# Feed-forward in 32 tiles of 128 tokens, h on token rows and then turned, squares as row sums, its weights made ternary in attention's last step

## The chip, the cores and the metric

One core of a Trainium2 chip runs the whole program. The metric is the device time of one execution in microseconds (us). Engines are called PE (TensorE; its weight loads appear as PEld), DVE (VectorE), ACT (ScalarE), POOL (GpSimd) and SP (SyncE, which here only issues DMAs). They run side by side, each through its own list in order, and meet at semaphores.

## What is computed

Two layers over 4096 tokens of width 256: attention, a feed-forward with ternary weights, a state-space layer, and a mixture of experts. The change touches the end of attention and the feed-forward. Cut to that part, the reference is:

```python
def _ternary_linear(x, w):
    alpha = jnp.mean(jnp.abs(w))
    w_t = jnp.sign(w) * (jnp.abs(w) > 0.5 * alpha).astype(w.dtype)
    w_q = w + jax.lax.stop_gradient(w_t - w)
    rms = jnp.sqrt(jnp.sum(x * x, axis=-1, keepdims=True)) / jnp.sqrt(d)
    return jnp.einsum('bsd,fd->bsf', x / (rms + EPS), w_q)

x = x + attention(layernorm(x))              # ends with  out @ out_w + out_b
n = layernorm(x)
h = jax.nn.gelu(_ternary_linear(n, w_up), approximate=False)     # 256 -> 1024
x = x + _ternary_linear(h, w_down)                               # 1024 -> 256
x = x + state_space(layernorm(x)); x = x + experts(layernorm(x))
```

## The kernel before

The program is a row of phases with a barrier between them: `phase_qkv`, `phase_attention`, `phase_ffn`, `phase_ssm`, `phase_moe`. Each engine's list in a phase is written out by hand; nothing reorders it. `g.x` holds all 4096 tokens in SBUF as 32 tiles of 128 token rows. Precise products are made from a high and a low part of an operand (fp32r): ACT copies the high part, DVE subtracts to get the low part, and PE multiplies both.

Attention runs 17 steps of 20 rounds. Step i makes the maxima of head pair i on DVE and the probabilities of pair i-1 on ACT. In the last step (i = 16) there are no maxima left: DVE has only `reciprocals` and `normalise` of the last heads, POOL masks with `drop_future_keys`, ACT does the exponentials, PE the scores, `times_v` and `sums`. SP's list ends there with `load_mrow`.

The feed-forward works in 8 chunks of 512 tokens. `phase_ffn` first loads `out_w`, `out_b` and the two weights (SP, L938 to L943), with `up32` and `dn32` lying in the tile `ffn_h`. For chunk 0 it turns the attention output (`turn_attention`, on `att_st`, a copy made by DMA), projects it, normalises and turns it again (`th`, `tl`). Then DVE makes the weights ternary (L1057 to L1070), with one product on PE (L1208) for the means. Then a loop over chunks, with the front of chunk b+1 woven into the back of chunk b:

- PE: `up_product` (L1153, L1154): weights stand still, 512 tokens of `th` and `tl` move, so h comes out with the 1024 features on partitions. `down_product` (L1162, L1163) takes `hh` and `hl` as they are. `sums_of_squares` (L1170) sums over partitions.
- ACT: `gelu` (L1086) from PSUM to `ffn_h`, `high` (L1090) from `ffn_h` to `ffn_hh`, the square roots (L1109, L1110, L1119).
- DVE: `low` (L981) from `ffn_h` and `ffn_hh` to `ffn_hl`, the projection's sum into x (L1002), statistics (L1010, L1018), the normal form (L1030), `tl` (L1035), and the output sum into x (L1049).
- POOL: squares of h (L962) and their sum over eight tiles (L965), one after another, and `out_b` added to x (L954).

PE may not start the next chunk's projection before the output sums of the last, and `sums_of_squares` waits for POOL's whole list of 15 operations. The eight PSUM banks hold `ps_t` (2), `ps_y` (2), `ps_u` (2), `ps_r` (1), with one left.

Of the kernel before, what the change touches and what calls it, by code (L numbers as in the profile page):

```python
# [7 lines left out]
F32 = mybir.dt.float32  # L8
# [7 lines left out]
P = 128  # L16
# [3 lines left out]
CT = 512  # L20
# [52 lines left out]


# [376 lines left out]

def ring_of_maxima():

    ring = []
    for i in range(PAIRS + 1):
        for r in range(ROUNDS):
# [9 lines left out]
            if r == 16 and i < PAIRS:  # L466
                ring.append(("turned", 2 * i))
            if r == 18 and i:
                ring.append(("sums", 2 * i - 2))
# [21 lines left out]
def phase_attention(nc, top, g):  # L491


    with ExitStack() as ctx:
# [14 lines left out]
        ones = sb("att_ones", [1, CT])  # L509
        onesr = sb("att_onesr", [1, 1, CT], FR)  # L510
        ps_m = pb("ps_m", [P, BANKS, CT])
        ps_s = pb("ps_s", [P, BANKS_OF_SCORES, CT])
        ps_o = pb("ps_o", [P, CT])
        FINAL = SEQ // P * SELW

        init = sem("att_init")
        ones_r = sem("att_ones_r")
# [17 lines left out]
        fin_used = sem("fin_used")  # L535

# [39 lines left out]
        with nc.Block() as block:  # L576
            @block.sync
            def _(sp):
                for side in range(2):
                    load_stacks(sp, 0, side)  # L580
                sp.wait_ge(ones_r, 1 + START)
                for u in range(SETS):
                    for at in range(0, P, HALF):
                        for r in (at + STACK, at + STACK + 1):
                            sp.dma_start(k_st[u][r:r + 1, :].bitcast(F32).rearrange("o (c t) -> o c t", t=CT),
                                         onesr[0:1, :, :].bitcast(F32).broadcast_to([1, SEQ // CT, CT]))\
                              .then_inc(ones_in, 16)
                for i in range(PAIRS):
# [3 lines left out]
                    for side in range(2):  # L592
                        load_mrow(sp, i, side)
                for side in range(2):
                    sp.wait_ge(mrow_in[side], PAIRS * 32 + START)

# [32 lines left out]
            def _(dve):  # L629
                dve.memset(ones[:, :], 1.0).then_inc(own, 1)  # L630
                dve.memset(maxes[:, :, :, :], -3e38).then_inc(own, 1)
                dve.wait_ge(own, 2 + START)
                dve.tensor_copy(onesr[:, 0, :], ones[:, :]).then_inc(ones_r, 1)
# [41 lines left out]

                def step(i):
# [73 lines left out]
            def _(pe):  # L750
# [3 lines left out]
                def bank_is_free(entry):  # L754
                    if PLACE[entry] >= BANKS:
# [5 lines left out]
                        elif kind == "turned":  # L761
                            pe.wait_ge(m_lo, n + 1 + START)
                        else:
                            pe.wait_ge(fin_used, n + 1 + START)
# [56 lines left out]
                def step(i):  # L821
                    now, before, old = i < PAIRS, 0 < i, 1 < i
                    for r in range(ROUNDS):
# [13 lines left out]
                        if r == 16 and now:  # L837
                            turn(i, 0)
                        if r == 18 and before:
# [9 lines left out]
FF = 1024  # L849
KF = FF // P  # L850


def phase_ffn(nc, top, g):


    with ExitStack() as ctx:
# [3 lines left out]
        ow32 = sb("ow32", [P, KD, D])  # L860
        owh = sb("owh", [P, KD, D], FR)
        owl = sb("owl", [P, KD, D], FR)
        ob = sb("ob", [P, D])

        hf = sb("ffn_h", [P, KF, CT])
        raw = hf[:, :, :].rearrange("p k n -> p (k n)")
        up32 = raw[:, 0:KD * FF].rearrange("p (k n) -> p k n", n=FF)
        dn32 = raw[:, KD * FF:KD * FF + KF * D].rearrange("p (k n) -> p k n", n=D)
        up = sb("up_ternary", [P, KD, FF], FR)
        dn = sb("dn_ternary", [P, KF, D], FR)  # L870
        absum = sb("absum", [P, 2])
        alpha = sb("alpha", [P, 2])
        alpha_neg = sb("alpha_neg", [P, 2])
        att_st = sb("att_st", [P, TPC, D])
        ones = sb("ffn_ones", [P, P])
        stats = sb("ffn_stats", [P, TPC, 6])
        mv = sb("ffn_mv", [P, TPC, 2])
        sd = sb("ffn_sd", [P, TPC])
        xn = sb("ffn_xn", [P, TPC, D])
        sv = sb("ffn_sv", [P, TPC])  # L880
        rr = sb("ffn_rr", [P, TPC])
        ath = sb("ffn_ath", [P, KD, CT], FR)
        atl = sb("ffn_atl", [P, KD, CT], FR)
        hrms = sb("ffn_hrms", [P, TPC])
        hrr = sb("ffn_hrr", [P, TPC])
        th = sb("ffn_th", [P, KD, CT], FR)
        tl = sb("ffn_tl", [P, KD, CT], FR)
        hh = sb("ffn_hh", [P, KF, CT], FR)
        hl = sb("ffn_hl", [P, KF, CT], FR)
        below = g.v[:, 0:KD * FF // D, :].rearrange("p t n -> p (t n)")  # L890
        ps_t = pb("ffn_ps_t", [P, KD, CT])
        ps_y = pb("ffn_ps_y", [P, TPC, D])
        ps_u = pb("ffn_ps_u", [P, 2, CT])
        ps_r = pb("ffn_ps_r", [P, CT])

        ow_in = sem("ow_in")
        w_in = sem("ffn_w_in")
        setup = sem("ffn_setup")
        ones_ready = sem("ffn_ones_ready")
        ow_hi = sem("ow_hi")  # L900
        ow_lo = sem("ow_lo")
        al_ps = sem("alpha_ps")
        own_front = sem("ffn_own_front")
        own_back = sem("ffn_own_back")
# [1369 lines left out]
```

## Time and profile before

| | |
|---|---|
| three runs | 2620.78, 2635.20, 2635.19 us; median 2635.19 |
| the profiled execution | 2621.94 us; its span 2620.2 us |
| PE busy over the span | 2295.3 us (88%) |
| DVE, ACT, POOL busy | 1829.6 (70%), 1452.3 (55%), 725.4 us (28%) |
| end of attention, by DVE's last instruction | 990.34 us |
| feed-forward | 990.34 to 1279.81 us: 289.5 us |
| state-space layer, then experts from | 1281.1, then 1632.6 us |
| granted TensorE clock | 0.89 in a chunk of the feed-forward, 0.99 in the experts |

All times inside the execution count from the start of its span. The page gives busy time of whole engines and the chain that ended last. Because barriers part the phases, a phase's length is read from its border instructions in the timeline, and what a chunk costs from a table of windows.

### The profile page before, as it was taken

Reading aid. Unit: us, or ns where it says so; the run is one execution under the profiler, and the core shown is the slowest. Engines: PE = TensorE matmul, PEld = TensorE weight load, DVE = VectorE, ACT = ScalarE, POOL = GpSimd, SP = SyncE. Lnnn points to the kernel's source line nnn. Section 1 sums busy time; section 2 is a strip of 40 time slices with the busy share of each in tenths; the row PEclk is TensorE's granted clock in tenths of the full one; section 3 lists DMA queues with packets and bytes.
Section 4 is the critical chain, followed back from the end, with each engine's and each line's share of the span. In section 5 each row is a group of like instructions: output and inputs, shape, how many; then the busy total and the mean of one; then the engine's idle time right before and its main releaser. Section 6 shows DMA issues by size and latency. Waiting matters only on the chain. (4 is left out here: it accounts for less than half of the span.)

```text
span 2620.2 us, 48098 instructions
## 1 busy us (share of the span) xinstructions
PE 2295.3 (88%) x15160; PEld 1660.0 (63%) x15160; DVE 1829.6 (70%) x4161; ACT 1452.3 (55%) x3292; POOL 725.4 (28%) x895
## 2 busy tenths in 40 slices
PE   5789999999999994777538785999999999999997
PEld 5643333333334333766428275888899999999997
DVE  5589989988898934777544745433377787787775
ACT  3418877877787882444311101332267777777775
POOL 0001111111111112777540842774012222222112
PEclk9859999999999996888769885999999999999999
DMA  4552123113112101000020014122357667666764
GB/s 161 185 69 29 26 34 42 26 26 50 26 26 36 16 2 63 16 16 9 7 32 0 0 71 142 33 96 82 77 169 211 196 198 214 204 190 210 210 189 109
DMA packets 156637, 229.07 MB, mean 87 GB/s; under 512 B 25744, under 2 KB 94368, under 8 KB 153312
## 3 DMA queue, kind: packets, MB, share of 16 engines
q1 hardware_dynamic: 135936, 204.62, 28.3%
q0 software_dynamic: 16352, 18.69, 4.0%
q10 hardware_dynamic: 4224, 4.19, 0.5%
q8 instruction: 66, 1.08, 0.2%
q14 instruction: 59, 0.48, 0.1%
HBM read 166.47 MB, written 49.95 MB: 83 GB/s over the span
## 5 line engine op out<-in xcount | busy, mean ns | idle before, releaser
L714 ACT ACTIVATE probs<-ps_s 128x512 f32<-128x512 f32 (+3 forms) x1240 | 578.5, 535 | 164.2 <-PE ps_s L791 157.1
L648 DVE TENSOR_REDUCE maxes<-ps_m 128x1 f32<-128x512 f32 x768 | 481.5, 682 | 0.0
L772 PE MATMUL ps_m<-k_stack,q_stack 48*128 48x512 f32 (+3 forms) x1280 | 449.8, 443 | 22.8 <-DMA k_stack<-q_k_hi 18.6
L791 PE MATMUL ps_s<-q_stack,k_stack 50*128 50x512 f32 (+3 forms) x1240 | 412.0, 422 | 28.1 <-ACT probs L714 19.4
L791 PEld LDWEIGHTS ps_s<-q_stack,k_stack 50*128 50x128 f32 x1240 | 201.1, 188 | 351.4 <-ACT probs L714 328.3
L806 PE MATMUL ps_o<-probs,v_stack 128*32 128x512 f32 (+3 forms) x2560 | 326.9, 550 | 12.8 <-ACT o_sb L722 9.9
L2087 ACT ACTIVATE moe_silu<-ex_ps_g 128x256 f32<-128x256 f32 (+3 forms) x376 | 157.5, 419 | 293.8 <-PE ex_ps_u L145 195.4
L619 POOL TENSOR_SCALAR_AFFINE_SELECT probs<-probs 128x128 f32<-128x128 f32 (+1 forms) x320 | 115.5, 361 | 728.3 <-ACT probs L714 728.3
L644 DVE CUSTOM_DVE_ANT_0 max_out<-ps_m,const 128x512 f32<-128x512 f32 (+3 forms) x512 | 237.8, 487 | 54.4 <-PE ps_m L772 43.3
L143 PE MATMUL ex_ps_y<-moe_dnh,moe_hh 128*128 128x256 f32 (+1 forms) x880 | 271.5, 309 | 0.0
L2034 DVE TENSOR_TENSOR moe_h<-moe_silu,ex_ps_u 128x256 f32<-128x256 f32 (+1 forms) x329 | 153.4, 466 | 159.2 <-ACT moe_silu L2087 157.1
L772 PEld LDWEIGHTS ps_m<-k_stack,q_stack 48*128 48x128 f32 x1280 | 217.1, 194 | 57.4 <-DVE maxes L648 23.3
L144 PE MATMUL ex_ps_y<-moe_dnl,moe_hh 128*128 128x256 f32 (+1 forms) x880 | 248.5, 282 | 0.0
L145 PE MATMUL ex_ps_y<-moe_dnh,moe_hl 128*128 128x256 f32 (+1 forms) x880 | 248.0, 282 | 0.0
L2005 POOL DMA_INDIRECT out<-moe_y,moe_token x78 | 123.2, 1579 | 446.0 <-ACT moe_y L2061 261.6
L143 PE MATMUL ex_ps_g<-moe_xth,moe_uph 128*128 128x256 f32 (+3 forms) x752 | 227.1, 302 | 2.4 <-DVE moe_xtl L2020 2.4
L144 PE MATMUL ex_ps_g<-moe_xtl,moe_uph 128*128 128x256 f32 (+3 forms) x752 | 227.0, 302 | 0.0
L145 PE MATMUL ex_ps_g<-moe_xth,moe_upl 128*128 128x256 f32 (+3 forms) x752 | 226.9, 302 | 0.0
L145 PE MATMUL ex_ps_u<-moe_xth,moe_upl 128*128 128x256 f32 (+1 forms) x658 | 198.4, 301 | 0.0
L144 PE MATMUL ex_ps_u<-moe_xtl,moe_uph 128*128 128x256 f32 (+1 forms) x658 | 198.3, 301 | 0.0
L143 PE MATMUL ex_ps_u<-moe_xth,moe_uph 128*128 128x256 f32 (+1 forms) x658 | 198.3, 301 | 0.0
L1645 DVE TENSOR_TENSOR moe_upl<-moe_up,moe_uph 128x512 fp32r<-128x512 f32 (+1 forms) x312 | 188.9, 648 | 1.6
(240 smaller groups left out, 5023.9 us busy)
## 6 DMA issues: line engine op xcount, KB each, us to landing
moe_up<-in_w_up SPq DMA_DIRECT2D x80, 768.0 KB, 6.5
moe_up<-in_w_up SPq DMA_DIRECT2D x40, 512.0 KB, 6.5
moe_dn<-in_w_down SPq DMA_DIRECT2D x40, 512.0 KB, 3.8
moe_dn<-in_w_down SPq DMA_DIRECT2D x40, 384.0 KB, 3.2
slots_in<-moe_zero SPq DMA_DIRECT2D x39, 256.0 KB, 2.1
moe_rows<-slots_in SPq DMA_DIRECT2D x39, 256.0 KB, 5.7
q_k_hi<-qkh SPq DMA_DIRECT2D x8, 1024.0 KB, 4.2
q_k_lo<-qkl SPq DMA_DIRECT2D x8, 1024.0 KB, 6.4
```

The costliest lines, as they stand in the source:

```text
L143: pe.matmul(out, wh, xh, start=start, stop=False)
L144: pe.matmul(out, wh, xl, start=False, stop=False)
L145: return pe.matmul(out, wl, xh, start=False, stop=stop)
L644: dve.tensor_tensor_reduce(max_out[:, nth % 2, 0:w], scored, g.const[:, C_MASK + CT - w:C_MASK + CT], 1.0, -3e38, ALU.add, ALU.max, out).t ...
L648: dve.reduce_max(out, scored, AX.X).then_inc(max_used, 1)
L714: act.activation(probs[:, n % (3 * TPC), q0:], bank_of_score(n)[:, q0:], ACT.Exp, scale=SCALE)\
L772: pe.matmul(bank(("max", i * PT + x))[:, 0:w], q_st[u][at:at + STACK, t * P:(t + 1) * P], k_st[u][at:at + STACK, c * CT:c * CT + w], start ...
L791: pe.matmul(bank_of_score(n)[:, q0:], k_st[u][at:at + SCORED, kt * P:(kt + 1) * P], q_st[u][at:at + SCORED, c * CT + q0:(c + 1) * CT], sta ...
L806: mm = pe.matmul(ps_o[rows, q0:], v_st[(2 * p + side) % 4][:, kt, :], probs[:, (p * PT + x) % (3 * TPC), q0:], start=kt == 0, stop=kt == c ...
L1645: eng.tensor_tensor(self.upl[:, n, :, 0:c], self.up32[:, n, :, 0:c], self.uph[:, n, :, 0:c].bitcast(F32), ALU.subtract).then_inc(self.up_l ...
L2034: dve.tensor_tensor(h32[0:fw(m), n % 2, 0:nt], silu[0:fw(m), n % 2, 0:nt], ups, ALU.mult)\
L2087: act.activation(silu[0:fw(m), n % 2, 0:nt], ps_g[0:fw(m), n % 2, 0:nt], ACT.Silu)\
```

## The change

The feed-forward is rewritten, and its loop is written out for all chunks. It walks 32 tiles of 128 tokens, in slots s. In slot s PE does `up_product(s)`, `turn_h(s-1)` and `down_product(s-4)`; four slots make one block of 512 tokens, and the block's work of the front stands in fixed slots j = s mod 4: `turn_attention` at j = 0, `turn_normal` and half a `project` at j = 2, the other half at j = 3.

- In `up_product` the tokens stand still and the weights move, so h comes out with 128 tokens on partitions and 1024 features in a row. After Gelu, `turn_h` turns it with eight transposes on PE into `ffn_ps_h`; `high` and `low` read that PSUM tile.
- The squares are one operation on DVE per tile (`tensor_tensor_reduce`, a row sum), and POOL has no work left in the phase. The sums over partitions on PE go away.
- The attention output is turned straight from `g.att`; the copy by DMA goes away.
- Weights, `out_w` and `out_b` are loaded into `g.v` in attention's last step, once the last head's v is staged. DVE sums their magnitudes, makes them ternary and adds `out_b` to all of x in that step, from round 4 of its list; PE makes the means at the end of round 12.
- h has 3 buffers, `hh` and `hl` have 4, `th` and `tl` two; PSUM holds `ps_t`, `ps_u`, `ps_h`, `ps_y` with 2 banks each, and `ps_y` is a ring of half projections and down products.

```diff
@@ module
+LAG = 4
+SLOTS = TILES + LAG + 1
@@ phase_attention, SP, behind its last load_mrow
+                sp.wait_ge(v_in, HEADS + START)
+                for dst, src in ((g.up32, g.up_t.rearrange("(k p) n -> p k n", p=P)),
+                                 (g.dn32, g.down_t.rearrange("(k p) n -> p k n", p=P)),
+                                 (g.ow32, g.out_w.rearrange("(k p) n -> p k n", p=P)),
+                                 (g.ob, g.out_b.rearrange("(o n) -> o n", o=1).broadcast_to([P, D]))):
+                    sp.dma_start(dst, src).then_inc(w_in, 16)
@@ phase_attention, DVE
+                        if i == PAIRS and r == 4:
+                            weights_absum()
+                            weights_to_ternary()
+                            output_bias()
@@ phase_attention, PE
+                        if r == WEIGHTS_SCALED and i == PAIRS:
+                            pe.wait_ge(absummed, 3 + START)
+                            bank_is_free(("alpha", 0))
+                            pe.matmul(bank(("alpha", 0))[:, 0:2], all_ones[:, :], absum[:, :], start=True, stop=True)\
+                              .then_inc(al_ps, 1)
@@ phase_ffn, PE
-                        pe.matmul(ps_u[:, m % 2, :], up[:, k, w], th[:, k, :], start=k == 0, stop=False)
-                        last = pe.matmul(ps_u[:, m % 2, :], up[:, k, w], tl[:, k, :], start=False, stop=k == KD - 1)
...
+                            pe.matmul(ps_u[:, half, :], th[:, b % 2, k, cols], up[:, k, w], start=k == 0, stop=False)
+                            last = pe.matmul(ps_u[:, half, :], tl[:, b % 2, k, cols], up[:, k, w], start=False,
+                                             stop=k == KD - 1)
...
+                def turn_h(t):
+                    for half in range(2):
+                        pe.wait_ge(h_ready, 2 * t + half + 1 + START)
+                        if t:
+                            pe.wait_ge(h_lo, 2 * (t - 1) + half + 1 + START)
+                        for m in range(4):
+                            c = half * CT + m * P
+                            last = pe.transpose(ps_h[:, half, m * P:(m + 1) * P], hf[:, t % OF_H, c:c + P], ident)
+                        last.then_inc(ht_ps, 1)
...
+                for s in range(SLOTS):
+                    b, j = s // TPC, s % TPC
+                    if tile(s):
+                        up_product(s)
+                    if j >= 2 and there(b + 2):
+                        project(b + 2, j - 2)
+                    if tile(s - 1):
+                        turn_h(s - 1)
+                    if j == 0 and there(b + 2):
+                        turn_attention(b + 2)
+                    if j == 2 and there(b + 1):
+                        turn_normal(b + 1)
+                    if tile(s - LAG):
+                        down_product(s - LAG)
@@ phase_ffn, POOL and DVE
-                        pool.tensor_tensor(hf[:, m, :], hf[:, m, :], hf[:, m, :], ALU.mult).then_inc(h_sq, 1)
...
+                    dve.tensor_tensor_reduce(squared[:, t % 2, :], hf[:, t % OF_H, :], hf[:, t % OF_H, :], 1.0, 0.0,
+                                             ALU.mult, ALU.add, ssq[:, b % 2, j:j + 1]).then_inc(h_sq, 1)
@@ phase_ffn, ACT, behind a slot's two gelu and two high
+                    if j == 0:
+                        if there(b + 2):
+                            attention_high(b + 2)
+                        if there(b - 1):
+                            h_deviation(b - 1)
+                        if there(b + 1):
+                            deviation(b + 1)
```

On DVE, before, the setup of the weights stands in the feed-forward behind the low part of chunk 1's attention output (`ffn_atl`) and ahead of the loop:

```order
L986 TENSOR_TENSOR ffn_atl<-ffn_ps_t,ffn_ath 128x1024 [waits at_hi]
L1057 TENSOR_REDUCE absum<-ffn_h 128x1 [waits ffn_w_in]
L1058 TENSOR_REDUCE absum<-ffn_h 128x1
L1061 TENSOR_SCALAR alpha<-ffn_ps_r 128x2 [waits alpha_ps]
L1063 TENSOR_SCALAR alpha_neg<-alpha 128x2 [waits ffn_setup]
L1068 TENSOR_SCALAR v<-ffn_h,alpha_neg 128x2048 [waits ffn_setup]
L1070 SCALAR_TENSOR_TENSOR up_ternary<-ffn_h,alpha,v 128x2048 [waits ffn_setup]
```

In the changed kernel it stands on DVE in attention's last step, between the sums of the third last head and those of the last two (`rden`, `att`), with the eight additions of `out_b` (L721) behind it:

```order
L692 TENSOR_TENSOR att<-ps_m,rden 128x16x16 [waits att_dve_own]
L700 TENSOR_REDUCE absum<-v 128x1 [waits ffn_w_in]
L700 TENSOR_REDUCE absum<-v 128x1
L705 TENSOR_SCALAR alpha<-ps_m 128x2 [waits alpha_ps]
L708 TENSOR_SCALAR alpha_neg<-alpha 128x2 [waits alpha_read]
L712 TENSOR_SCALAR v<-v,alpha_neg 128x2048 [waits alpha_read]
L714 SCALAR_TENSOR_TENSOR up_ternary<-v,alpha 128x2048 [waits ffn_compared]
L712 TENSOR_SCALAR v<-v,alpha_neg 128x2048 [waits ffn_compared]
L714 SCALAR_TENSOR_TENSOR dn_ternary<-v,alpha 128x2048 [waits ffn_compared]
L721 TENSOR_TENSOR x<-x,v 128x1024 [waits ffn_compared]
L721 TENSOR_TENSOR x<-x,v 128x1024 x7
L686 RECIPROCAL rden<-ps_m 128x16 [waits fin_used,fin_ps]
```

So the whole setup has moved from ahead of the first up product to the end of the phase before, and the sums of the last two heads now stand behind it.

On DVE in the loop, before, the normal form of the next chunk follows its statistics, and `tl` and `ffn_atl` follow at once:

```order
L1018 BN_AGGR ffn_mv<-ffn_stats 128x2 [waits ffn_own_front]
L1018 BN_AGGR ffn_mv<-ffn_stats 128x2 x3
L1023 ISA
L1024 SCALAR_TENSOR_TENSOR ffn_rr<-ffn_sd,ffn_sv 128x4 [waits ffn_sd_ready]
L131 REGISTER_ALU
L1027 RECIPROCAL ffn_rr<-ffn_rr 128x4 [waits ffn_own_front]
L1030 TENSOR_SCALAR ffn_xn<-x,ffn_mv,ffn_rr 128x256 [waits ffn_rr_ready]
L1030 TENSOR_SCALAR ffn_xn<-x,ffn_mv,ffn_rr 128x256 x3
L1035 TENSOR_TENSOR ffn_tl<-ffn_ps_t,ffn_th 128x1024 [waits ffn_xt_hi]
```

In the changed kernel the same stretch (slots j = 0 and j = 1 of a block, on DVE) has a tile's output sum (L1237), its low parts (L1209) and the squares of a tile (L1221) between the inverse deviation and the normal form (L1203):

```order
L1165 TENSOR_TENSOR ffn_atl<-ffn_ps_t,ffn_ath 128x1024 [waits at_hi]
L1228 TENSOR_SCALAR ffn_hrr<-ffn_hrms 128x4 [waits hrms_ready]
L1230 RECIPROCAL ffn_hrr<-ffn_hrr 128x4 [waits ffn_dve_own]
L1194 SCALAR_TENSOR_TENSOR ffn_rr<-ffn_sd,ffn_sv 128x4 [waits ffn_xn_ready,ffn_sd_ready]
L1197 RECIPROCAL ffn_rr<-ffn_rr 128x4 [waits ffn_dve_own]
L1237 SCALAR_TENSOR_TENSOR x<-ffn_ps_y,ffn_hrr,x 128x256 [waits hrr_ready,dn_ps]
L1209 TENSOR_TENSOR ffn_hl<-ffn_ps_h,ffn_hh 128x512 [waits h_hi] x2
L1221 ISA ffn_squared,ffn_ssq<-ffn_h 128x1024 [waits h_squared,h_ready]
L1221 ISA ffn_ssq 128x1
L1203 TENSOR_SCALAR ffn_xn<-x,ffn_mv,ffn_rr 128x256 [waits ffn_xt_turned,ffn_rr_ready]
L1203 TENSOR_SCALAR ffn_xn<-x,ffn_mv,ffn_rr 128x256 x3
```

The normal form of the next block has moved behind the work of a whole tile, and the low parts now read PSUM (`ffn_ps_h`).

On PE in a slot j = 0 of the changed kernel the second half of a tile's turn, the next attention turn and the down product of four slots before follow one another:

```order
L1060 MATMUL ffn_ps_h<-const,ffn_h 128x128 [waits h_lo,h_ready]
L1060 MATMUL ffn_ps_h<-const,ffn_h 128x128 x3
L1008 MATMUL ffn_ps_t<-const,att 128x128 [waits ffn_xt_lo,at_lo]
L1008 MATMUL ffn_ps_t<-const,att 128x128 x7
L1069 MATMUL ffn_ps_y<-dn_ternary,ffn_hh 128x256 [waits h_lo,proj_read]
L1070 MATMUL ffn_ps_y<-dn_ternary,ffn_hl 128x256
```

Before, the last up product of a chunk is followed at once by that chunk's own down products:

```order
L1154 MATMUL ffn_ps_u<-ffn_tl,up_ternary 128x512
L1162 MATMUL ffn_ps_y<-dn_ternary,ffn_hh 128x256 [waits h_lo,proj_read]
L1163 MATMUL ffn_ps_y<-dn_ternary,ffn_hl 128x256
L1162 MATMUL ffn_ps_y<-dn_ternary,ffn_hh 128x256 [waits h_lo]
L1163 MATMUL ffn_ps_y<-dn_ternary,ffn_hl 128x256
L1162 MATMUL ffn_ps_y<-dn_ternary,ffn_hh 128x256 [waits h_lo]
```

The wait for the low part, which stood between an up product and a down product of the same 512 tokens, now lies three slots back.

## Rows read from the trace of the kernel before

**Rows 1.** Timeline, phase borders: start, length (us), engine, line, operation, count [idle before <-releaser].

```profile
989.92 0.42 DVE L671 TENSOR_TENSOR att<-ps_m,rden 128x256 f32<-128x256 f32 x1
...
992.72 0.41 SPq L939 DMA_DIRECT2D ow<-in_out_w  x1
...
998.34 1.97 PE L1135 MATMUL ffn_ps_t<-const,att_st 128*128 128x128 f32 x8 [8.76 <-DMA att_st<-att]
...
1015.92 1.23 DVE L1035 TENSOR_TENSOR ffn_tl<-ffn_ps_t,ffn_th 128x1024 fp32r<-128x1024 f32 x1 [3.12 <-ACT ffn_th L1114]
...
1034.80 0.79 PE L1153 MATMUL ffn_ps_u<-ffn_th,up_ternary 128*128 128x512 f32 x1 [8.16 <-DVE dn_ternary L1070]
...
1278.15 1.66 DVE L1049 SCALAR_TENSOR_TENSOR x<-ffn_ps_y,ffn_hrr,x 128x256 f32<-128x256 f32 x4
```

**Rows 2.** Windows, one chunk and the experts: stretch, length, PE, PEld, DVE, ACT, POOL busy (count), PEclk, DMA.

```profile
1098.80:1128.80 30.00, 23.94 (x142) 20.89 (x141) 21.95 (x31) 12.83 (x22) 21.76 (x16) 0.89 0.04 15
...
1640.00:2620.00 980.00, 966.54 (x7082) 905.28 (x7082) 646.33 (x1446) 589.45 (x1508) 272.12 (x279) 0.99 0.54 159
```

**Rows 3.** Groups by line and shape, 1068 to 1278 us: busy, mean ns | idle before, releasers.

```profile
L1162 PE MATMUL ffn_ps_y<-dn_ternary,ffn_hh 128*128 128x256 f32 x224 | 74.4, 353 | 32.2 <-DVE ffn_hl L981 19.1 <-DVE x L1002 13.2
L981 DVE TENSOR_TENSOR ffn_hl<-ffn_h,ffn_hh 128x512 fp32r<-128x512 f32 x56 | 71.0, 1291 | 21.6 <-ACT ffn_hh L1090 21.6
...
L1030 DVE TENSOR_SCALAR ffn_xn<-x,ffn_mv,ffn_rr 128x256 f32 x20 | 23.2, 1220 | 0.2
```

**Rows 4.** Timeline, products that follow one another, at the higher and the lower clock.

```profile
1124.85 0.28 PE L1162 MATMUL ffn_ps_y<-dn_ternary,ffn_hh 128*128 128x256 f32 x1
...
1124.97 0.28 PE L1163 MATMUL ffn_ps_y<-dn_ternary,ffn_hl 128*128 128x256 f32 x1
...
1129.37 0.39 PE L1153 MATMUL ffn_ps_u<-ffn_th,up_ternary 128*128 128x512 f32 x1
...
1129.60 0.39 PE L1154 MATMUL ffn_ps_u<-ffn_tl,up_ternary 128*128 128x512 f32 x1
...
1142.28 0.58 PE L1162 MATMUL ffn_ps_y<-dn_ternary,ffn_hh 128*128 128x256 f32 x1 [2.18 <-DVE x L1002]
...
1142.66 0.42 PE L1163 MATMUL ffn_ps_y<-dn_ternary,ffn_hl 128*128 128x256 f32 x1
...
1142.87 0.41 PE L1162 MATMUL ffn_ps_y<-dn_ternary,ffn_hh 128*128 128x256 f32 x1
```

**Rows 5.** Chain that ended last, a piece in the experts: start, us, engine, tile, line, count.

```profile
1662.53 0.87 PE ex_ps_t L2123 x8
```

**Rows 6.** Timeline, single operations of DVE and ACT that price the new ones.

```profile
934.02 0.68 DVE L644 CUSTOM_DVE_ANT_0 max_out<-ps_m,const 128x512 f32<-128x512 f32 x1
...
1011.43 1.38 DVE L1030 TENSOR_SCALAR ffn_xn<-x,ffn_mv,ffn_rr 128x256 f32<-128x256 f32 x4
...
1129.44 1.28 ACT L1086 ACT_TABLE_LOAD   x1 [0.15 <-issue]
...
1130.73 1.08 ACT L1086 ACTIVATE ffn_h<-ffn_ps_u 128x512 f32<-128x512 f32 x2
...
1255.11 0.69 DVE L981 TENSOR_TENSOR ffn_hl<-ffn_h,ffn_hh 128x512 fp32r<-128x512 f32 x1 [1.81 <-ACT ffn_hh L1090]
```

**Rows 7.** Timeline, attention's last step and the weights' setup before.

```profile
946.54 0.59 SPq L571 DMA_DIRECT2D q_stack<-ml  x1
...
969.72 1.07 PE L806 MATMUL ps_o<-probs,v_stack 128*32 128x128 f32 x8
...
986.20 0.64 POOL L619 TENSOR_SCALAR_AFFINE_SELECT probs<-probs 128x512 f32<-128x512 f32 x1 [1.69 <-ACT probs L714]
...
1021.47 2.28 DVE L1057 TENSOR_REDUCE absum<-ffn_h 128x1 f32<-128x2048 f32 x1
...
1032.10 2.35 DVE L1070 SCALAR_TENSOR_TENSOR dn_ternary<-ffn_h,alpha,v 128x2048 fp32r<-128x2048 f32 x1
```

**Rows 8.** DMA issues, 985 to 1040 us: name, queue, count, KB each, median us to landing.

```profile
ffn_h<-in_down_t SPq DMA_DIRECT2D x1, 1024.0 KB, 10.8
```

More of the change, by code:

```diff
@@ L846, in _, with ring_of_sums @@
                 sums(HEADS - 1)
-FF = 1024
-KF = FF // P
+LAG = 4
+SLOTS = TILES + LAG + 1
+def ring_of_sums():
+    ring = [("project", a, half) for a in range(2) for half in range(2)]
+    for s in range(SLOTS):
+        if s % TPC >= 2 and s // TPC + 2 < CHUNKS:
+            ring.append(("project", s // TPC + 2, s % TPC - 2))
+        if 0 <= s - LAG < TILES:
+            ring.append(("down", s - LAG))
+    return ring
+SUMS = ring_of_sums()
+PLACE_OF_SUM = {entry: at for at, entry in enumerate(SUMS)}
 def phase_ffn(nc, top, g):
@@ L930, in phase_ffn, with tile @@
+        def tile(t):
+            return 0 <= t < TILES
         sem.start()
         with nc.Block() as block:
[L933 to L945 removed]
@@ new lines, in spread @@
+                def spread(a):
+                    dve.wait_ge(p_read, 2 * a + 2 + START)
+                    for j in range(TPC):
+                        st.add(dve.bn_stats(stats[:, j, :], g.x[:, a * TPC + j:a * TPC + j + 1, :]))
+                    st.last()
+                    if a >= 2:
+                        dve.wait_ge(xn_ready, a - 1 + START)
+                    for j in range(TPC):
+                        last = dve.bn_aggr(mv[:, a % 2, j, :], stats[:, j, :])
+                    last.then_inc(var_ready, 1)
@@ new lines, in _ @@
+                for s in range(SLOTS):
+                    b, j = s // TPC, s % TPC
+                    if tile(s - LAG - 1):
+                        add_output(s - LAG - 1)
+                    for half in range(2):
+                        if tile(s - 1):
+                            low(s - 1, half)
+                    if tile(s):
+                        squares(s)
+                    if j == 0:
+                        if there(b + 2):
+                            attention_low(b + 2)
+                        if there(b - 1):
+                            invert_h(b - 1)
+                        if there(b + 1):
+                            invert(b + 1)
+                    if j == 1 and there(b + 1):
+                        normal(b + 1)
+                    if j >= 2 and there(b + 2):
+                        add_projection(b + 2, j - 2)
+                    if j == 2 and there(b + 1):
+                        normal_low(b + 1)
+                    if j == 3 and there(b + 2):
+                        spread(b + 2)
```

547 lines of the change are left out of this document (256 added, 291 removed).

## The prediction

> **What bounds the kernel now.** I read the timeline at the phase borders first. The last instruction of attention ends at 990.34 us, the first of the feed-forward is issued at 992.72, its first up product starts at 1034.80, and its last output sum ends at 1279.81 [rows 1]. So the phase takes 289.5 us: 42 us before the loop, and about 30 us for each of eight chunks. Nothing else of the program is changed, except the last step of attention.
>
> Then the windows. In one 30.0 us chunk PE is busy 23.94, DVE 21.95, POOL 21.76 and ACT 12.83 us, and the granted clock is 0.89 [rows 2]. No engine fills the chunk, so dependences bound it. The groups by line tell which: PE idles 32.2 us in 210 us ahead of the down product, 19.1 of it for the low part on DVE and 13.2 for the projection's sum on DVE [rows 3]. DVE is late because POOL works beside it: the low part takes 1.29 us on average, against 0.69 us for the first one of a chunk, ahead of which POOL's squares have nothing to start on, and the normal form takes 1.22 us an operation, against 1.38 us for all four ahead of the loop [rows 3, 6].
>
> **What the new loop costs PE.** Pitches from products that follow one another at the higher clock: 0.23 us (0.234 below) for 512 columns and 0.12 (0.119) for 256; eight transposes in the middle of a stream take 0.87 us [rows 4, 5]. A block of four tiles has 32 products of 512 columns (7.5 us), 24 of the projection (2.9), 64 down products (7.6) and 48 transposes, 32 of them new (5.2): 23.2 us. The four sums over partitions are gone. A slot is 1.87 + 0.87 + 1.90 = 4.65 us; j = 0 adds a turn (5.5), j = 2 half a projection and a turn (6.95), j = 3 half a projection (6.1).
>
> **What it costs DVE and ACT.** From DVE's 21.95 us of a chunk I take 8 x 1.29 and 4 x 1.22 off, and put 8 x 0.69 (low), 1.38 (normal form) and four row sums of 1024 elements on. No row has a row sum of that length. The nearest is DVE's two-operand maximum over 512 columns, 0.68 us [rows 6]: the bounds are 0.68 and twice that, 1.36, and I take 1.28, near the upper end, since the elements double. That gives 18.8 us, under PE's 23.2. The low price rests on POOL being empty; at 1.29 the sum would be 23.6, and DVE would be the bound by a little. ACT has the same operations as before, 12.8 us.
>
> **Where a block can still wait.** In steady state up products wait for a Gelu of the tile before (a slot back), the turn of h for the low part of the tile before, and down products run four slots behind, so their operands are long there. The one close place is `turn_normal` at j = 2, behind a chain that starts at j = 0 with `turn_attention`. From the block's start that turn ends at 3.6 us, and I allow 0.2 until ACT sees it. Then come the copy of its high part (1.0, as many elements as two Gelus at 1.08), a table load (1.28), three roots of four elements (between nothing and three Gelus, 1.6; I take 0.65), the next load with its gap (1.43), two Gelus (1.08), two high parts (1.08), the second low part (0.69), a row sum (1.28), the normal form (1.38), and 0.2 for semaphores [rows 6]: 13.9 us. PE gets there at 5.5 + 4.65 + 1.87 + 1.43 + 0.87 = 14.3. So the chain is hidden with 0.4 us to spare; I allow 0.3 us a block for what I can't see, and take 23.5 us. Behind a late `turn_normal` the down product of the same slot is queued, then everything of the next slots, so each us of lateness is one per block, in seven blocks.
>
> The table load here is 1.28 us, and the Gelu behind it starts when it ends [rows 6]. The Trainium skill ("ScalarE: Activation LUTs", What ACT_TABLE_LOAD costs) counts a drain of about 1.38 us on top of each switch, 2.66 us in all. This trace shows no such drain; by that rule the chain would be 2.8 us longer, 2.4 of it uncovered, and the time about 15 us more than mine.
>
> **The ends of the loop.** Chunk 0's first turn starts at 998.34, after its DMA, and its `tl` ends at 1017.15 [rows 1]: 18.8 us. The changed kernel turns from `g.att` at once, with the same work behind it, and has chunk 1's projection to finish, about 1 us: 19.8. Slots 0 to 3 have 14.7 us of PE work (no down products), but two table loads, Gelu, high and low of the first tiles are not covered yet: 4.2 us more, bounded by nothing and by one serial pass of 8 us. Behind slot 31 one turn and four down products remain (8.5 us), the last two waiting for output sums that need the squares' root, and a last sum: 10.3.
>
> **What moves into attention.** In the last step SP issues its last row at 946.54 + 0.59 [rows 7]. The weights come behind; the slower one took 10.8 us to land [rows 8], so with four issues ahead of one another they are there by about 960, and the two sums of 2.28 us are done by 965. PE reaches the end of round 12 at about 971, behind the product of 969.72 [rows 7]: no wait. Were the DMAs 6 us later, PE would wait there, and with it the exponentials. The whole setup was 13.0 us on DVE (1021.47 to 1034.45) [rows 7]; without its sums some 7.9 us follow the means, to 979. Eight additions of `out_b`, priced as the 1.23 us of another 1024-element operation [rows 1], end at 989, and the last two heads' sums, queued behind them, would end as before, near 990.4. But POOL's last four masks (0.64 us each [rows 7]) share this stretch: between nothing and 9.8 us, if every addition takes twice its price; I take 2.5.
>
> **The sum.** 2.4 (barrier, 990.34 to 992.72 [rows 1]) + 19.8 + 18.9 + 7 x 23.5 + 10.3 + 2.5 = 218.4 us against 289.5: 71 us less. On the profiled execution's 2621.94 that is 2551. The three runs lie at 2621 and twice at 2635, with the median 13 above the profile; by the median the same gain gives 2564. I put the forecast between, at 2557.
>
> **Rivals.**
>
> *The chain through DVE and ACT sets the block* (26 to 28.5 us). For it: 0.4 us of slack only, and DVE at 80%, in strict order, with every late high part holding the squares behind it. Against it: POOL is empty, so the prices are the short ones. 7 x (2.5 to 5) = 18 to 35 us more: 2575 to 2592, and 2569 to 2599 by either level of the runs.
>
> *Tiles run one after another.* If the turn's PSUM tile or the order of DVE's list let no two tiles overlap, a tile costs up 1.87, Gelu 0.8, turn 0.87, high 1.3, low 0.75, down 1.9, sum 0.4: 7.9 us, with the front work 9.1, and 32 of them 291 us in place of 194: 2557 + 97 = 2654, no change that can be told. Against it: three buffers of h, four of its parts, and down products four slots back.
>
> *The lower clock* (slower). After a wait of 2.18 us PE's pitch is 0.21 in place of 0.12 [rows 4]: the 1.2 GHz level in place of 2.4. If short waits in every slot keep it there, a block takes 43 us, and seven of them 139 us more: about 2690. It decides from half of the time at the lower clock (71 of 139). Against it: in the experts, where PE is as full as here, the granted clock is 0.99 [rows 2], with transposes among the products at full pitch [rows 5]. The Trainium skill ("TensorE: Matmul & The Clock Gate", Part 4: PE-mode transpose) says that transposes do not count as PE activity the way products do. By that rule the 5.2 us of a block are as good as idle for the clock; the row shows transposes that run at the higher clock, not that they hold it.
>
> **How the numbers follow.** Forecast 0.62, with its own range 2540 to 2572 (gain 63 to 81, by either of the two levels of the runs); chain 0.25; one after another 0.07; lower clock 0.06. Leaving out the last two and a little of both ends, the range is 2539 to 2600. About 1% of the time, 26 us, is what a measurement can tell from no change: faster 0.87 (forecast and chain), same 0.07, slower 0.06.
>
> **What would show it.** In the changed profile: first up product about 20 us after the phase's first instruction; up products of tiles 4b and 4b+4 23 to 24 us apart; granted clock 0.97 or more in the loop; low parts near 0.69 us; squares 1.2 to 1.3; DVE's idle time ahead of high parts, PE's idle time ahead of `turn_normal` under 1 us a block; attention ending by 993. Low parts of over 1 us, a block over 26 us, or attention ending after 1000 would make it wrong.

## The result, and the profile after

The changed kernel takes 2544.4 us (median of four runs, 2536.1 to 2553.5) against 2628.5 us for the kernel before on the same chip: ratio 0.968, 95% interval 0.963 to 0.974. The profiled execution took 2536.12 us, 85.8 less than that of before. The forecast was 2557 us, from a gain of 71 us.

From attention's last instruction to its own last output sum the feed-forward now takes 204.0 us (990.36 to 1194.38) in place of 289.5 [rows 1], so it holds 85.5 of the 85.8 us. Whole times of either kernel also move ahead of the feed-forward: attention's last step takes 43.8 to 56.0 us in the twelve profiles, with TensorE's clock (last section), and it begins between 940.8 and 953.3 us. So the experiments are compared by the feed-forward's length, counted in this way, beside the run times.

Timeline of the changed kernel at the phase borders (columns as in [rows 1], to which these rows answer):

```profile
989.94 0.42 DVE L692 TENSOR_TENSOR att<-ps_m,rden 128x256 f32<-128x256 f32 x1
...
992.38 1.94 PE L1008 MATMUL ffn_ps_t<-const,att 128*128 128x128 f32 x8 [2.86 <-PEq L110]
...
1013.68 0.40 PE L1048 MATMUL ffn_ps_u<-up_ternary,ffn_th 128*128 128x512 f32 x1
...
1193.90 0.48 DVE L1237 SCALAR_TENSOR_TENSOR x<-ffn_ps_y,ffn_hrr,x 128x256 f32<-128x256 f32 x1 [1.39 <-PE ffn_ps_y L1070]
```

The first up product comes 23.3 us behind attention's end; before it was 44.5. Windows of the changed kernel (columns as in [rows 2]): the front, slots 0 to 3, one block of the loop, and the end:

```profile
990.36:1013.90 23.54, 14.40 (x73) 13.80 (x74) 9.84 (x23) 6.66 (x8) 0.00 (x0) 0.60 0.00 0
1013.90:1035.00 21.10, 19.09 (x114) 16.84 (x113) 15.56 (x33) 14.08 (x23) 0.00 (x0) 0.92 0.00 1
...
1081.00:1104.00 23.00, 23.00 (x170) 21.57 (x169) 18.17 (x41) 13.88 (x24) 0.00 (x0) 1.00 0.00 1
...
1173.00:1194.40 21.40, 20.86 (x162) 19.75 (x161) 12.26 (x24) 9.27 (x17) 0.00 (x0) 1.00 0.00 1
```

PE is busy for the whole of a block, at the higher clock (1.00; 0.89 before); DVE has 18.2 us of work, POOL none. From the first up product to the last output sum PE waits once, for the first tiles' Gelu (engine, tile and line, what it waited for: us in all, times, longest):

```profile
PE ffn_ps_u L1048 <- ACT ffn_h L1126: 2.0, 1, 2.0
```

The groups by line over six blocks (columns as in [rows 3]) show that nothing holds PE ahead of the down product, where it idled 32.2 us before, that a low part takes 0.68 us in place of 1.29, and squares 1.22:

```profile
L1069 PE MATMUL ffn_ps_y<-dn_ternary,ffn_hh 128*128 128x256 f32 x199 | 50.2, 291 | 0.0
...
L1209 DVE TENSOR_TENSOR ffn_hl<-ffn_ps_h,ffn_hh 128x512 fp32r<-128x512 f32 x50 | 32.1, 684 | 26.8 <-ACT ffn_hh L1133 26.8
L1221 DVE CUSTOM_DVE_ANT_0 ffn_squared<-ffn_h 128x1024 f32<-128x1024 f32 x25 | 30.4, 1216 | 0.0
```

Block lengths are read from PE's timeline: the first up product of tiles 4, 16, 20, 24 and 28, and behind the last tile the turn of its h.

```profile
1032.03 0.48 PE L1048 MATMUL ffn_ps_u<-up_ternary,ffn_th 128*128 128x512 f32 x1
...
1101.23 0.40 PE L1048 MATMUL ffn_ps_u<-up_ternary,ffn_th 128*128 128x512 f32 x1
...
1124.28 0.40 PE L1048 MATMUL ffn_ps_u<-up_ternary,ffn_th 128*128 128x512 f32 x1
...
1147.33 0.40 PE L1048 MATMUL ffn_ps_u<-up_ternary,ffn_th 128*128 128x512 f32 x1
...
1166.85 0.40 PE L1048 MATMUL ffn_ps_u<-up_ternary,ffn_th 128*128 128x512 f32 x1
...
1185.31 1.03 PE L1060 MATMUL ffn_ps_h<-const,ffn_h 128*128 128x128 f32 x8
```

Blocks take 23.05 us, but the block of tiles 24 to 27 takes 19.5, and that of tiles 28 to 31 takes 18.5: no front work is left for them.

### The profile page after: what moved, and what is told of

Its sections match the earlier page's. It is cut to its first block and busy times, and to the rows that moved or that the text cites. A ratio compares the mean times of both kernels' runs of the same rounds, so it can differ in the third digit from the quotient of the medians.

```text
span 2534.1 us, 48091 instructions
## 1 busy us (share of the span) xinstructions
PE 2279.4 (90%) x15352; PEld 1658.8 (65%) x15352; DVE 1809.8 (71%) x4241; ACT 1458.6 (58%) x3294; POOL 552.5 (22%) x766
## 5 line engine op out<-in xcount | busy, mean ns | idle before, releaser
L826 PE MATMUL ps_m<-k_stack,q_stack 48*128 48x512 f32 (+3 forms) x1280 | 449.4, 442 | 23.1 <-DMA k_stack<-q_k_hi 18.9
L860 PE MATMUL ps_o<-probs,v_stack 128*32 128x512 f32 (+3 forms) x2560 | 325.9, 549 | 13.2 <-ACT o_sb L774 9.0
L826 PEld LDWEIGHTS ps_m<-k_stack,q_stack 48*128 48x128 f32 x1280 | 216.7, 193 | 57.6 <-DVE maxes L669 23.3
```

Of the source, the lines that this page charges most:

```text
L826: pe.matmul(bank(("max", i * PT + x))[:, 0:w], q_st[u][at:at + STACK, t * P:(t + 1) * P], k_st[u][at:at + STACK, c * CT:c * CT + w], start ...
L860: mm = pe.matmul(ps_o[rows, q0:], v_st[(2 * p + side) % 4][:, kt, :], probs[:, (p * PT + x) % (3 * TPC), q0:], start=kt == 0, stop=kt == c ...
```

## Experiments

Feed-forward in each profile: 289.5 us before, 204.0 changed; a second profile of the changed kernel gave 204.2. The version with the filled front has two profiles as well, each other variant one.

**The setup back in the feed-forward.**

```diff
@@ attention's last step, DVE
-                            weights_absum()
-                            weights_to_ternary()
+                            dve.wait_ge(w_in, 32 + START)
                             output_bias()
@@ phase_ffn, DVE
                 normal_low(0)
+                dve.wait_ge(w_in, 32 + START)
+                for n, w in enumerate((g.up32, g.dn32)):
+                    dve.tensor_reduce(absum[:, n:n + 1], w, AX.XY, ALU.add, apply_absolute_value=True)\
+                       .then_inc(absummed, 1)
...
```

> The changed kernel with one part undone: the two weights are loaded and made ternary in the feed-forward again, on DVE behind the first `tl`; `out_b` and `out_w` stay in attention's last step. Theory (the setup was worth its length, because PE waits for it ahead of the first up product): DVE is free for it at 1012.1 us of the changed kernel's profile, the setup takes 13.0 us [rows 7], so the first up product comes at about 1025 in place of 1013.7, and the time is 11 to 15 us longer than the changed kernel. Rival (the place of the setup hardly matters, the gain is all in the loop): under 4 us longer.

Measured: the feed-forward takes 216.4 us, 12.3 more (median 2556.7 us). PE waits for the setup ahead of the first up product:

```profile
1003.82 0.42 DVE L688 TENSOR_TENSOR att<-ps_m,rden 128x256 f32<-128x256 f32 x1
...
1038.01 0.79 PE L1053 MATMUL ffn_ps_u<-up_ternary,ffn_th 128*128 128x512 f32 x1 [7.87 <-DVE dn_ternary L1273]
...
1220.12 0.48 DVE L1245 SCALAR_TENSOR_TENSOR x<-ffn_ps_y,ffn_hrr,x 128x256 f32<-128x256 f32 x1 [1.39 <-PE ffn_ps_y L1075]
```

34 us from attention's end to the first up product, 10.5 more. The other 1.9 us lie behind it, but not in a wait: as in the changed kernel, PE then waits only for the first tiles' Gelu, 2.0 us. Behind its wait of 7.87 us PE starts at the lower clock, and the first tile's eight products take about 0.43 us each in place of 0.23 (window columns as in [rows 2]; the changed kernel has 1.00 here):

```profile
1038.00:1042.40 4.40, 4.39 (x17) 3.51 (x17) 3.06 (x10) 1.20 (x2) 0.00 (x0) 0.59 0.02 4
```

So the move is worth 12 of the 85 us, some 2 of them by the clock.

**PE's work made longer: h turned twice.**

```diff
-                        for m in range(4):
+                        for m in 2 * tuple(range(4)):
```

> The changed kernel with each of h's eight transposes done twice, into the same place: 32 x 8 more, 0.79 to 0.87 us per tile. Theory (PE's work alone sets the block): 32 x 0.8 = 25 to 28 us longer, blocks of 26.3 us, granted clock still 1.00. Rival (another engine or the chain sets the block, PE has time to spare): under 10 us. Second rival (transposes do not hold the clock): the granted clock falls below 0.95 in the loop and the time grows by more than 35 us.

Measured: 229.5 us, 25.5 more (median 2577.5). One block:

```profile
1103.00:1129.00 26.00, 26.00 (x199) 24.66 (x198) 17.99 (x39) 14.12 (x23) 0.00 (x0) 1.00 0.00 1
```

PE is full again, and each us given to it is a us of time. It is also an estimate of the price of the new layout: the turns of h cost some 25 us, and the loop as a whole is faster all the same. The clock stays at 1.00 with 80 transposes among a block's 200 products.

**The chain to the normal form made longer.**

```diff
                     if j == 1 and there(b + 1):
+                        for n in range(4):
+                            dve.wait_ge(busied, 4 * b + n + 1 + START)
+                            dve.tensor_tensor(busy[:, 1, :], busy[:, 0, :], busy[:, 0, :], ALU.mult).then_inc(busied, 1)
                         normal(b + 1)
```

> The changed kernel with four additional products of 128x512 on DVE (0.69 us each, 2.75 in all, scratch to scratch) ahead of each normal form in the loop. In the changed kernel's profile the normal form ends 1.0 us ahead of the place where PE turns it. Theory (the chain is hidden, with 1.0 us to spare): each of the seven normal forms comes 1.75 us late, 12 us longer, less if PE has other waits to lose; PE then waits ahead of the transposes of `ffn_xn`. By the slack of the prediction (0.4 us) it would be 16 us. Rival (the block has several us to spare there): under 3 us.

Measured: 218.5 us, 14.5 more (median 2565.7), 2.1 per normal form. The timeline shows 2.86 us of added work and PE idle 1.77 us ahead of the turn:

```profile
1064.76 2.86 DVE L1275 TENSOR_TENSOR ffn_busy<-ffn_busy 128x512 f32<-128x512 f32 x4
...
1067.54 1.38 DVE L1205 TENSOR_SCALAR ffn_xn<-x,ffn_mv,ffn_rr 128x256 f32<-128x256 f32 x4
...
1068.97 1.09 PE L1020 MATMUL ffn_ps_t<-const,ffn_xn 128*128 128x128 f32 x8 [1.77 <-DVE ffn_xn L1205]
```

2.86 less 1.77 leaves 1.1 us of slack. The chain is hidden, as predicted, but close under the surface; the end lies between the 12 us expected and the 16 by the predicted slack.

**PE's work made shorter: no product with `hl`.**

```diff
-                        pe.matmul(y, hh[:, t % OF_SPLIT, m, :], dn[:, m, :], start=m == 0, stop=False)
-                        last = pe.matmul(y, hl[:, t % OF_SPLIT, m, :], dn[:, m, :], start=False,
+                        last = pe.matmul(y, hh[:, t % OF_SPLIT, m, :], dn[:, m, :], start=m == 0,
                                          stop=m == KF - 1)
```

> The changed kernel without the products of `hl` in the down product (left out: half of its 512 products, 0.95 us per tile); DVE still makes `hl`. Theory (PE alone sets the block, the chain behind it has 1.0 us to spare): PE's work falls to 19.25 us a block, but PE reaches the turn of the normal form 1.9 us earlier, which uses up the slack and leaves 0.9 us of waiting: blocks of 20.1 us, 22 to 26 us shorter in all. If nothing else held it: 30 us shorter. If DVE (18.2 us of work) or ACT held the block: under 18 us shorter.

Measured: 182.8 us, 21.2 less (median 2522.6), just under the expected 22 to 26. A window of about one block, and the waits of PE in the loop:

```profile
1073.00:1094.00 21.00, 20.48 (x141) 18.42 (x140) 18.83 (x42) 13.90 (x24) 0.00 (x0) 1.00 0.00 1
```

```profile
PE ffn_ps_t L1018 <- DVE ffn_xn L1202: 3.4, 6, 1.7
...
PE ffn_ps_u L1048 <- ACT ffn_h L1125: 3.0, 6, 2.0
```

Of the 3.0 us for Gelu (`ffn_h`) 2.0 are the first tiles' wait, which the changed kernel has too. In a steady block, of 20.3 us, PE is still busy 19.8 us and waits 0.3 us for the normal form, as the theory said though less than its 0.9, and 0.2 for Gelu, which it had left out; the longest wait, 1.7 us for the normal form, is in the block of tiles 24 to 27, for which no later chunk is left to turn and project. So PE remains the bound, and the chain to the normal form is what it meets first; DVE, with 18.1 us, is not the bound.

**POOL made busy beside the new loop.**

```diff
+            @block.gpsimd
+            def _(pool):
...
+                for n in range(4 * TILES):
+                    if n % 4 == 0:
+                        pool.wait_ge(h_ready, 2 * (n // 4) + 2 + START)
+                    pool.wait_ge(busied, n + 1 + START)
+                    pool.tensor_tensor(busy[:, 1, :], busy[:, 0, :], busy[:, 0, :], ALU.mult).then_inc(busied, 1)
```

> The changed kernel with POOL made busy again: per tile four products of 128x512 from one scratch tile to another, which nothing waits for; about the work that POOL had before (16 operations a block, 21.8 us). Theory (POOL beside DVE is what makes DVE slow): low parts go from 0.65 to 1.1 to 1.3 us each, DVE's 18.2 us of a block to 23 to 27, the chain to the normal form grows by 1.5 to 4 us where it has 1.0 to spare, and a block takes 24 to 27.5 us in place of 23.05: 7 to 30 us longer. Rival (DVE was late before because of the order of its list, POOL does not matter): DVE's operations keep their length, under 2 us longer.

Measured: 239.4 us, 35.4 more (median 2583.4), more than the 7 to 30 expected. The groups by line over some six blocks:

```profile
L1232 DVE CUSTOM_DVE_ANT_0 ffn_squared<-ffn_h 128x1024 f32<-128x1024 f32 x25 | 36.6, 1464 | 0.0
L1220 DVE TENSOR_TENSOR ffn_hl<-ffn_ps_h,ffn_hh 128x512 fp32r<-128x512 f32 x50 | 32.0, 682 | 24.8 <-ACT ffn_hh L1144 24.8
...
L1214 DVE TENSOR_SCALAR ffn_xn<-x,ffn_mv,ffn_rr 128x256 f32<-128x256 f32 x24 | 27.1, 1190 | 0.0
```

The theory holds in its main point and misses in a part: the normal form grows from 0.35 us (four in 1.38) to 1.19, the squares from 1.22 to 1.46, but the low part does not grow at all. Steady blocks take 27.3 us, and that follows from the chain, not from DVE's sum of 23 us. The longer squares and normal form add 3.6 us to the chain, against 1.1 of slack, and 2.4 us is what PE waits for the normal form in such a block (4.5 in the longest case). The other 1.8 us come behind the wait, where the clock is lower: 0.84 from the turn to the block's end, and 1.00 from the block's start to the wait.

```profile
1106.10 1.34 PE L1029 MATMUL ffn_ps_t<-const,ffn_xn 128*128 128x128 f32 x8 [2.44 <-DVE ffn_xn L1214]
```

```profile
1106.10:1116.51 10.41, 10.41 (x68) 10.07 (x69) 6.76 (x11) 3.31 (x5) 5.08 (x5) 0.84 0.00 1
```

**The same with the low part read from SBUF alone.**

```diff
                 dve.tensor_tensor(hl[:, t % OF_SPLIT, 4 * half:4 * half + 4, :],
-                                  ps_h[:, half, :].rearrange("p (m t) -> p m t", t=P),
+                                  hh[:, t % OF_SPLIT, 4 * half:4 * half + 4, :].bitcast(F32),
```

> The variant with a busy POOL, in which DVE's low part takes both operands from SBUF (`hh` less `hh`) in place of `ps_h` (PSUM) less `hh`; what is left out is the low part of h. In that variant the low parts kept 0.68 us beside POOL, while squares and normal forms, which read SBUF alone, grew. Theory (an operation of DVE that reads PSUM is not slowed by POOL, one that reads SBUF alone is): low parts take 1.2 to 1.3 us as in the kernel before, and the time is 10 to 40 us longer than with the PSUM operand. Rival (low parts ran when POOL happened to wait): they stay at 0.7 us, same time within 5 us.

Measured: 265.3 us, 25.9 more than with the PSUM operand (2609.7 us). The group of the low part, which was 0.68 us:

```profile
L1220 DVE TENSOR_TENSOR ffn_hl<-ffn_hh 128x512 fp32r<-128x512 f32 x54 | 59.6, 1141 | 24.6 <-ACT ffn_hh L1144 24.6
```

So an operand in PSUM protects the low part from POOL. The Trainium skill ("SBUF — State Buffer", Who interferes with whom) puts it by the inputs in SBUF: an instruction of DVE with two of them contends with one of POOL that reads SBUF, one with at most one, outside the modes that use both ports, does not. The two variants agree with it: 0.68 us with one input in SBUF, 1.14 with two.

**POOL made idle in the kernel before.**

```diff
-                        pool.tensor_tensor(hf[:, m, :], hf[:, m, :], hf[:, m, :], ALU.mult).then_inc(h_sq, 1)
+                        pool.tensor_tensor(hf[:, m, 0:4], hf[:, m, 0:4], hf[:, m, 0:4], ALU.mult).then_inc(h_sq, 1)
```

(and the sums over tiles likewise)

> The kernel before with one change: POOL's squares and their sums over eight tiles take 4 columns in place of 512, so the squares are left out but for those columns, while every operation and every wait between operations stays. Theory (POOL's work slowed DVE and that made the waits ahead of the down product): low parts fall from 1.29 to 0.69 us, normal forms from 1.22 to 0.35, DVE's 21.95 us of a chunk to about 14, and a chunk from 30.0 to 24 to 27 us: 24 to 48 us shorter than the kernel before, out of the 85 that the change gave. Rival (the order sets the chunk: down products right behind their low parts, the projection behind the output sums): the chunk stays above 29 us, under 8 us shorter.

Measured: 246.7 us, 42.8 less than before (median 2587.6). The groups of [rows 3] in this variant, and one whole chunk, from up product to up product; ahead of them a whole chunk of the kernel before, which is 30.8 us long (the 30.0 us of [rows 2] are not quite one):

```profile
1098.03:1128.81 30.78, 24.72 (x147) 21.55 (x146) 22.28 (x31) 13.45 (x24) 21.76 (x16) 0.89 0.04 17
```

```profile
L1162 PE MATMUL ffn_ps_y<-dn_ternary,ffn_hh 128*128 128x256 f32 x211 | 54.2, 295 | 13.2 <-DVE x L1002 7.1 <-DVE ffn_hl L981 5.4
...
L981 DVE TENSOR_TENSOR ffn_hl<-ffn_h,ffn_hh 128x512 fp32r<-128x512 f32 x56 | 37.9, 688 | 28.9 <-ACT ffn_hh L1090 28.9
...
L1030 DVE TENSOR_SCALAR ffn_xn<-x,ffn_mv,ffn_rr 128x256 f32 x20 | 6.9, 408 | 0.2
```

```profile
1125.99:1151.69 25.70, 22.03 (x146) 18.93 (x146) 16.18 (x31) 13.46 (x24) 6.47 (x16) 1.00 0.05 20
```

POOL's work was 42.8 us of the old loop's length: without it the wait ahead of the down product falls from 32.2 us in 210 to 13.2 in 170 (4.7 and 2.0 a chunk) and the chunk from 30.8 to 25.7. Of these 5.1 us 2.7 are PE's own products, at a clock of 1.00 in place of 0.89 (busy 22.0 us in place of 24.7); the rest are waits. The waits that went are for DVE; for POOL itself PE waits once in the old loop, 1.6 us at its end. With the 12.3 us of the setup, 55 of the 85 us have an experiment, if the two add up: one was measured in the old loop, the other in the new. Of the other 30, some 11 lie in the front, where the copy `att_st` and its wait of 8.8 us [rows 1] are gone, and some 19 behind the first up product (201.4 us in this variant, 180.7 in the changed kernel, less 1.9 of the setup), where layout, order and ring changed together; these were not tried apart.

**A version with the front's waits filled.**

```diff
                             weights_absum()
+                            output_bias()
                             weights_to_ternary()
-                            output_bias()
@@ phase_ffn, PE
+                def keep_warm(n):
+                    for k in range(n):
+                        pe.matmul(ps_u[:, k % 2, :], up[:, 0, 0:P], up[:, 0, 0:CT], start=True, stop=True)
...
                 turn_attention(0)
+                keep_warm(5)
...
                 turn_attention(1)
+                keep_warm(12)
                 turn_normal(0)
```

> The changed kernel with two edits that might make it shorter. (1) The eight additions of `out_b` stand ahead of the wait for the means in attention's last step, not behind the ternary weights. DVE waits 8.6 us there, and POOL's last four masks (0.81 to 1.61 us beside the additions, 0.64 before) have less beside them: attention's last step 0.5 to 1 us shorter. (2) PE does 5 and 12 products of 512 columns for nothing, in the two waits of the front (2.5 us ahead of the first projection, 4.65 us ahead of the first normal form's turn), where its clock was 0.60. Theory (the low clock there comes of PE's waits): the projection goes from 5.25 to 2.9 us and the turn from 1.97 to 0.87, the first up product comes 2 to 4 us earlier. Rival (the clock does not answer to this little work): 0, or up to 1 us later. In all 1 to 5 us shorter, too little for the runs' times to tell; the trace tells it by the phase's length.

Measured: 199.7 us, 4.4 less than the changed kernel (median 2542.6). PE's timeline in the front, with attention ending at 1002.05 here:

```profile
1005.67 2.48 PE L1076 MATMUL ffn_ps_u<-up_ternary 128*128 128x512 f32 x5
1008.48 0.36 PE L145 MATMUL ffn_ps_y<-owh,ffn_ath 128*128 128x256 f32 x1 [0.33 <-DVE ffn_atl L1171]
...
1011.44 1.04 PE L1008 MATMUL ffn_ps_t<-const,att 128*128 128x128 f32 x8
1012.23 3.01 PE L1076 MATMUL ffn_ps_u<-up_ternary 128*128 128x512 f32 x12
...
1017.12 1.09 PE L1018 MATMUL ffn_ps_t<-const,ffn_xn 128*128 128x128 f32 x8 [1.88 <-DVE ffn_xn L1209]
...
1020.92 0.40 PE L1048 MATMUL ffn_ps_u<-up_ternary,ffn_th 128*128 128x512 f32 x1
```

The projection takes 2.96 us (1008.48 to 1011.44) at the higher clock, the turn 1.09 in place of 1.97, and the first up product comes 18.9 us behind attention's end in place of 23.3. POOL's last four masks are back at 0.63 us. Both kernels ran again on one chip:

> The changed kernel, unaltered, beside the variant with the filled waits of the front, to compare the two on one chip. The feed-forward should last 204.0 us again, from attention's last instruction to its own last output sum; its whole time depends by about 11 us on whether TensorE's clock falls in attention's last step.

> The variant with the filled waits of the front and the earlier additions of `out_b`, beside the unaltered changed kernel. Theory: the feed-forward lasts 199.7 us again, and the median is 4 to 8 us below the changed kernel's. Rival (the first result was the luck of where the clock fell): a feed-forward of 204 us, medians within 3 us.

Measured: feed-forward 204.2 and 199.7 us; medians 2550.3 and 2543.9 us over six runs each. Against the kernel before the filled version has the ratio 0.966 (0.963 to 0.969), the changed kernel 0.969 (0.967 to 0.972): 6.4 us by the medians, with intervals that still overlap; that the front is 4.4 us shorter stands in both profiles.

## Why the prediction was right, and where its sum was off

| term | predicted | measured |
|---|---|---|
| barrier, to the first turn | 2.4 | 2.0 |
| fill, to the first up product | 19.8 | 21.3 |
| slots 0 to 3 | 18.9 | 18.4 |
| seven blocks | 164.5 | 153.3 |
| tail | 10.3 | 9.1 |
| attention's end later | 2.5 | 0.0 |
| sum | 218.4 | 204.0 |

**The mechanism** held in the main: the block is PE's own work, the normal form's chain is hidden, POOL's absence makes DVE short (for the low part by another reason, below), the setup is hidden behind attention. Neither rival of waits came: tiles overlap, and from tile 4 on PE waits for nothing in the loop. Nor did the lower clock: from there on the loop runs at 1.00, and it did so with 80 transposes in a block. The sentence of the Trainium skill ("TensorE: Matmul & The Clock Gate", Part 4: PE-mode transpose) that transposes do not count like products has no effect that these traces show.

**The term that was mis-sized** is "7 x 23.5". It charged every block the front work of a later one. But no chunk is left to turn and project for tiles 24 to 27 (19.5 us), nor one to normalise for tiles 28 to 31 (18.5): 4.0 and 5.0 us too many. The code says so (`there(b + 2)`, `there(b + 1)`), and the prediction had the prices; it multiplied a steady block by all. The remaining five blocks are 23.05 us each, PE's 23.2 of work without the 0.3 allowed for waits, 2.2 us less in all. So the blocks are 11.2 of the 14.4 us by which the sum was too long.

**The chain.** It was put at 13.9 us with PE there at 14.3. It ends 13.3 us into the block (1055.14 to 1068.39), and PE turns the normal form 14.2 us into it: 1.0 us of slack in place of 0.4, and 1.1 by the experiment. In it the table loads are as the row of before had them:

```profile
1059.96 1.28 ACT L1119 ACT_TABLE_LOAD   x1
...
1061.25 0.21 ACT L1119 ACTIVATE ffn_hrms<-ffn_ssq 128x4 f32<-128x4 f32 x1
...
1067.01 1.38 DVE L1203 TENSOR_SCALAR ffn_xn<-x,ffn_mv,ffn_rr 128x256 f32<-128x256 f32 x4
...
1069.38 1.04 PE L1018 MATMUL ffn_ps_t<-const,ffn_xn 128*128 128x128 f32 x8
```

The root starts 0.01 us behind the load. The drain that the Trainium skill counts ("ScalarE: Activation LUTs", What ACT_TABLE_LOAD costs) and the 15 us that would follow from it do not show.

**DVE.** 18.2 us a block against 18.8 predicted, squares 1.22 us and 0.08 for reading the sum against 1.28, low parts 0.68 against 0.69. Their price was right for a reason that was only half so: it "rests on POOL being empty", the prediction said, but the new low part, which reads PSUM, would have had it beside POOL too. What rests on an empty POOL is the normal form and the squares. The range's case of low parts at 1.29 was no risk of this kernel.

**The fill** was 1.5 us longer: `tl` ends 19.7 us behind the first turn, not 18.8, and chunk 1's projection, begun at the lower clock (4.3 us, 1009.4 to 1013.7), ends 1.6 us behind it, not 1.0.

**Attention's last step.** Loads, sums, means and ternary weights lay as predicted, to 978 us. The contention of masks and additions was there, with the masks as the ones that lost: the four cost 0.81 to 1.61 us in place of 0.64 [rows 7], and PE waited for one:

```profile
978.00 10.91 DVE L721 TENSOR_TENSOR x<-x,v 128x1024 f32<-128x1024 f32 x8
...
979.25 1.61 POOL L641 TENSOR_SCALAR_AFFINE_SELECT probs<-probs 128x512 f32<-128x512 f32 x1 [3.51 <-ACT probs L766]
...
980.96 1.06 PE L860 MATMUL ps_o<-probs,v_stack 128*32 128x512 f32 x8 [1.28 <-POOL probs L641]
```

In all PE waits 2.2 us for masks in this step, against 1.0 before, and 1.3 and 1.0 in the two profiles of the filled version, where the additions come earlier. The step is 44.8 us long in place of 43.8 (from SP's last `ml` row to the end), so the term of 2.5 measures 1.0. The 0.0 of the table is luck: the step had begun 0.9 us earlier than in the profile of before, so the end came out at the same 990.36. The prediction's sign of being wrong, attention ending after 1000, could not have told either: with the lower clock in that step attention ends at 1009.13 in the profile with the longer chain, and at 1001.63 with the old code and a light POOL.

**The level.** The forecast of 2557 stood 6 us above the sum's own 2551, between the profiled execution and the median. Against the median of 2628.5 on the same chip the gain is 84.2 us, so this step added 6 us to a sum that was 14 us too long. The forecast also gave its own bracket, 2540 to 2572 or a gain of 63 to 81 us. The gain lies outside it, and so does the profiled execution of 2536.12. The median of 2544.4 lies inside because the four runs spread from 2536.1 to 2553.5; that part is luck.

## What to carry to other kernels

Before multiplying a steady block by the count of blocks, walk the conditions of the first and last ones: work for a later block is missing at the end. A wait of PE can cost more than its length: 2.4 us beside a busy POOL were followed by 1.8 us at a lower clock. Where DVE is late, look at POOL beside it and at where DVE's operands lie: work taken off POOL, or an operand moved to PSUM, shortened operations of DVE that had not been touched. Additional work on the bounding engine can pay if the waits go with it: here PE does more per block than before (23.05 us against 22.0 in the old loop with a light POOL, both at a clock of 1.00), and the loop is faster. How much of that the turns of h bring by themselves was not tried.

## What the runs showed of the hardware

TensorE's clock can fall while PE is busy. In eight of the twelve profiles attention's last step took 54.8 to 56.0 us, in three 43.8 to 44.8, in one 48.1, with the old code as with the new. One window of the changed kernel, and three of the variant with the filled front, in that step (columns as in [rows 2]):

```profile
945.00:950.00 5.00, 4.29 (x30) 2.16 (x31) 0.17 (x2) 3.85 (x9) 0.58 (x2) 1.00 0.50 156
```

```profile
935.00:940.00 5.00, 4.66 (x37) 2.05 (x33) 4.43 (x20) 4.20 (x11) 1.27 (x2) 1.00 0.02 5
...
950.00:955.00 5.00, 5.00 (x21) 2.56 (x19) 0.22 (x1) 1.68 (x4) 0.29 (x1) 0.50 1.05 377
...
975.00:980.00 5.00, 4.01 (x33) 1.10 (x32) 0.00 (x0) 4.80 (x11) 0.69 (x3) 1.00 0.02 3
```

The clock is at 0.50 (1.2 GHz) from about 944 to 974 us, with PE busy 4.66 of 5.00 us ahead of the fall and 5.00 during most of it, and then returns to 1.00 (2.4 GHz). What sets it off stays open; it was not tried.

In the front the clock could be raised by work for nothing: with five products in the wait of 2.5 us ahead of it, the first projection ran at 0.12 us a product in place of 0.21.
